# Attention of layer 1: weighted sums formed transposed, once per batch, with the head sums from a second set of matmuls

## The edit

`weigh` runs once for each batch. The values of four heads (32 columns) are now stationary and the turned probabilities of all four tiles of the batch (512 columns) move past them, so that the result comes out transposed, four heads to 32 partitions. A second set of four matmuls of the same size has ones per head as the stationary operand and puts each head's sum on all of the partitions that the division needs it on. `divide` runs once for each batch and writes `attT` itself. `turn_att1` and `copy_attT` are gone, `pT` holds a whole batch, and a few waits and bank numbers follow.

```diff
         k_wide = sb("k_wide", [P, BATCHES, HEADS, KEYS])
-        v_head = sb("v_head", [P, BATCHES, HEADS, HD + 1])
+        v_head = sb("v_head", [P, BATCHES, HEADS, HD])
+        head_ones = sb("head_ones", [P, GROUP, HD])
         ctx_mean = sb("ctx_mean", [CTX, BATCHES])
...
         sc = sb("sc", [P, 3, HEADS, KEYS])
-        pT = sb("pT", [P, 2, SEQ])
-        head_scale = sb("head_scale", [P, 2, HEADS])
-        att = sb("att", [P, 2, TB, D])
+        pT_even = sb("pT_even", [P, TB, SEQ])
+        pT = (pT_even[:, :, :], staged[:, :, 0:SEQ])
+        head_scale = sb("head_scale", [P, SEQ])
         attT = back[:, :, 0, :, :]
...
         N_SMALL_DMAS = 10
-        WEIGHED = (7, 1)
+        WEIGHED, SUMMED = 7, 1
         SCORES = (2, 3, 6)
         ATTENDED0 = (4, 5, 7, 0)
-        PROJECTED = (4, 3, 1, 4)
+        PROJECTED = (4, 3, 6, 4)
         block = ctx.enter_context(nc.Block())
...
                 pe.wait_ge(sem("z_ready_a"), b + 1)
-                if b >= 3:
-                    pe.wait_ge(sem("attT_copied1"), b - 2)
+                if b >= 1:
+                    pe.wait_ge(sem("zT_copied_a"), b)
                 for t in range(TB):
...
-            def weigh(n):
-
-                pe.wait_ge(sem("pT_copied1"), n + 1)
-                if n >= 2:
-                    pe.wait_ge(sem("att_ready1"), n - 1)
-                w = GROUP * (HD + 1)
+            def weigh(b):
+
+                pe.wait_ge(sem("pT_copied1"), TB * (b + 1))
+                if b >= 1:
+                    pe.wait_ge(sem("att_ready1"), b)
+                heads = v_head[:, b, :, :]
                 for c in range(TB):
-                    m = mm(bank[WEIGHED[n % 2]][:, w * c:w * (c + 1)], pT[:, n % 2, P * c:P * (c + 1)],
-                           v_head[:, n // TB, GROUP * c:GROUP * (c + 1), :].rearrange("p h d -> p (h d)"), start=True, stop=True)
+                    mine = slice(GROUP * HD * c, GROUP * HD * (c + 1))
+                    mm(bank[WEIGHED][mine, :], heads[:, GROUP * c:GROUP * (c + 1), :].rearrange("p h d -> p (h d)"), pT[b % 2][:, c, :], start=True, stop=True)
+                for c in range(TB):
+                    mine = slice(GROUP * HD * c, GROUP * HD * (c + 1))
+                    m = mm(bank[SUMMED][mine, :], head_ones[:, :, :].rearrange("p h d -> p (h d)"), pT[b % 2][:, c, :], start=True, stop=True)
                 m.then_inc(sem("weighed1"), 1)
-
-            def turn_att1(b):
-
-                pe.wait_ge(sem("att_ready1"), TB * (b + 1))
-                if b >= 1:
-                    pe.wait_ge(sem("attT_copied1"), b)
-                pe.wait_ge(sem("zT_copied_a"), min(b + 3, BATCHES))
-                for t in range(TB):
-                    m = nc.tensor.transpose(bank[0][:, P * t:P * (t + 1)], att[:, b % 2, t, :], ident[:, :])
-                m.then_inc(sem("att_turned1"), 1)
...
                         mm(bank[3][:, 0:NT], ones_f[:, :], nan_seen[:, :], start=True, stop=True).then_inc(sem("nan_summed"), 1)
-                    if n >= 1:
-                        weigh(n - 1)
+                    if t == 0 and b >= 1:
+                        weigh(b - 1)
                     if t == 0 and b + 1 < BATCHES:
                         turn_a1(b + 1)
+                    if n >= 2:
+                        pe.wait_ge(sem("pT_copied1"), n - 1)
                     if 1 <= n < 5:
...
                     turn_probs1(n)
-                    if t == 2 and b >= 1:
-                        turn_att1(b - 1)
                 output1(0)
-                weigh(NT - 1)
+                weigh(BATCHES - 1)
...
             output1(1)
-            turn_att1(BATCHES - 1)
             output1(2)
...
                     p = slice(KEYS * r, KEYS * (r + 1))
-                    m = s.copy(v_head[p, :, r::GROUP, 0:HD], bank[7][p, :].rearrange("p (b h d) -> p b h d", b=BATCHES, d=HD)[:, :, r::GROUP, :])
+                    m = s.copy(v_head[p, :, r::GROUP, :], bank[7][p, :].rearrange("p (b h d) -> p b h d", b=BATCHES, d=HD)[:, :, r::GROUP, :])
                 m.then_inc(sem("v_head_ready"), 1)
...
                 act.wait_ge(sem("p_turned1"), n + 1)
-                s.copy(pT[:, n % 2, :], bank[4 + n % 2][:, :]).then_inc(sem("pT_copied1"), 1)
-
-            def copy_attT(b):
-                act.wait_ge(sem("att_turned1"), b + 1)
-                s.copy(attT[:, b, :, :].rearrange("p t q -> p (t q)"), bank[0][:, :]).then_inc(sem("attT_copied1"), 1)
+                b, t = divmod(n, TB)
+                if t == 0 and b >= 2:
+                    act.wait_ge(sem("weighed1"), b - 1)
+                s.copy(pT[b % 2][:, :, P * t:P * (t + 1)], bank[4 + n % 2][:, :].rearrange("p (c q) -> p c q", c=TB)).then_inc(sem("pT_copied1"), 1)
...
                         copy_zT1(b + 1)
-                    if t == 3 and b >= 1:
-                        copy_attT(b - 1)
                 copy_pT(NT - 1)
-                copy_attT(BATCHES - 1)
...
                 fill_b1(1)
-                dve.wait_ge(sem("v_cleared"), 1)
+                then_wait(v.memset(head_ones[:, :, :], 0.0))
                 for r in range(GROUP):
-                    m = v.memset(v_head[KEYS * r:KEYS * (r + 1), :, r::GROUP, HD:HD + 1].rearrange("p b h o -> p b (h o)"), 1.0)
+                    m = v.memset(head_ones[KEYS * r:KEYS * (r + 1), r, :], 1.0)
                 m.then_inc(sem("v_head_ready"), 1)
...
                         .then_inc(sem("clipped1"), 1)
-                    if n >= 3:
-                        divide(n - 3)
+                    if t == 2 and b >= 1:
+                        divide(b - 1)
                     if b < 2 and t == 0:
...
                 keep_att1(0)
-                divide(NT - 3)
-                divide(NT - 2)
-
-            def divide(n):
-
-                dve.wait_ge(sem("weighed1"), n + 1)
-                got = bank[WEIGHED[n % 2]][:, 0:HEADS * (HD + 1)].rearrange("p (h d) -> p h d", d=HD + 1)
-                then_wait(v.reciprocal(head_scale[:, n % 2, :], got[:, :, HD]))
-                v.tensor_tensor(att[:, n // TB % 2, n % TB, :].rearrange("p (h d) -> p h d", d=HD), got[:, :, 0:HD],
-                                head_scale[:, n % 2, :].unsqueeze(2).broadcast_to([P, HEADS, HD]), ALU.mult).then_inc(sem("att_ready1"), 1)
+
+            def divide(b):
+
+                dve.wait_ge(sem("weighed1"), b + 1)
+                then_wait(v.reciprocal(head_scale[:, :], bank[SUMMED][:, :]))
+                v.tensor_tensor(attT[:, b, :, :].rearrange("p t q -> p (t q)"), bank[WEIGHED][:, :], head_scale[:, :], ALU.mult)\
+                    .then_inc(sem("att_ready1"), 1)
...
             def keep_att1(b):
-                dve.wait_ge(sem("attT_copied1"), b + 1)
+                dve.wait_ge(sem("att_ready1"), b + 1)
                 mine = attT[:, b, :, :].rearrange("p t q -> p (t q)").bitcast(I32)
...
             add_attention1(0)
-            divide(NT - 1)
+            divide(BATCHES - 1)
             keep_att1(2)
```

## The computation

```python
attn = jnp.einsum('bhqd,bhkd->bhqk', q, k) * scale
attn = jnp.clip(attn, -CLAMP, CLAMP)
attn = jax.nn.softmax(attn, axis=-1)
attn = jnp.where(jnp.any(jnp.isnan(attn)), jnp.asarray(1.0 / Nkv, attn.dtype), attn)
x = jnp.einsum('bhqk,bhkd->bqhd', attn, v).reshape(B, Nq, Cq)
return x @ Wo + bo
```

## The kernel as it stood

| what | value |
|---|---|
| median of the runs | 338.69 us |
| the profiled execution's own time | 338.85 us |
| its span in the profile | 337.1 us |
| TensorE matmuls busy | 291.2 us (86%) |
| VectorE busy | 242.1 us (72%) |
| ScalarE busy | 170.2 us (50%) |
| GpSimd busy | 202.0 us (60%) |
| layer 1's attention loop, by the chain of waits | about 150 us to 192 us of the span |
| mean granted clock of the span | 0.912 of full speed |
| a 128x512 maximum on VectorE (L1507) | 688 ns |

### Profiler output for the unedited kernel

The page is one execution under the profiler, slowest core; times in us unless marked ns, Lnnn a source line. Parts: engine busy times, 40 slices in busy tenths (PEclk is TensorE's granted clock), DMA queues, the critical chain, the costliest instruction groups (busy, mean ns, idle before and its releaser), DMA issues.

```text
span 337.1 us, 7599 instructions
## 1 busy us (share of the span) xinstructions
PE 291.2 (86%) x2042; PEld 234.8 (70%) x2042; DVE 242.1 (72%) x777; ACT 170.2 (50%) x386; POOL 202.0 (60%) x216
## 2 busy tenths in 40 slices
PE   7965958999999999678999999798699999999910
PEld 4832428999999996234676766364399999999900
DVE  3778985977867773459987775557779777777736
ACT  3405354677777773406678703633045666565600
POOL 2363777777775447477995511167777777655520
PEclk9995797999999999959999965959989999999975
DMA  5891123434431110896000000001344343311137
GB/s 163 295 287 43 52 66 115 110 97 109 114 98 52 34 38 7 291 341 177 0 2 1 3 0 0 2 31 50 88 109 119 91 115 103 94 36 33 33 106 270
DMA packets 30420, 31.82 MB, mean 94 GB/s; under 512 B 5814, under 2 KB 21140, under 8 KB 30380
## 3 DMA queue, kind: packets, MB, share of 16 engines
q1 hardware_dynamic: 23676, 20.10, 21.3%
q0 software_dynamic: 4544, 8.54, 7.7%
q10 hardware_dynamic: 2160, 2.69, 2.4%
HBM read 20.52 MB, written 11.70 MB: 96 GB/s over the span
## 4 chain that ended last, share of the span: by engine, by line
PE 61%; DVE 19%; DMA 6%; ACT 6%; issue 4%; POOL 2%; DVEq 1%; ACTq 1%; POOLq 0%
PE bank L683 20%; PE bank L695 18%; PE bank L745 4%; PE bank L728 3%; DMA back<-contrib 3%; PE bank L505 3%; PE bank L794 2%; PE bank L673 2%; DMA contrib<-y_out,xs 2%; PE bank L791 2%; ACT row L940 2%; PE bank L734 2%; DVE hid L1441 1%; DMA x_sb<-in_x 1%; PE bank L620 1%
## 5 line engine op out<-in xcount | busy, mean ns | idle before, releaser
L424 POOL DMA_INDIRECT contrib<-y_out,xs x78 | 78.5, 1007 | 43.4 <-ACT y_out L987 33.0
L683 PE MATMUL bank<-xT,staged 128*128 128x128 f32 x624 | 85.9, 282 | 1.8 <-DVE staged L1431 1.2
L695 PE MATMUL bank<-w,hid 128*128 x624 | 83.4, 277 | 1.7 <-ACT hid L982 1.6
L436 POOL DMA_INDIRECT sent<-row,slot x64 | 63.0, 984 | 31.6 <-issue 18.8
L683 PEld LDWEIGHTS bank<-xT,staged 128*128 128x128 f32 x624 | 78.7, 198 | 2.4 <-ACT xT L976 1.3
L695 PEld LDWEIGHTS bank<-w,hid 128*128 128x128 f32 x624 | 75.9, 192 | 3.2 <-issue 3.0
L1441 DVE TENSOR_TENSOR hid<-bank,staged 128x512 f32<-128x512 f32 x78 | 53.9, 691 | 27.4 <-PE bank L683 25.5
L982 ACT ACTIVATE hid<-hid 128x512 f32<-128x512 f32 x78 | 49.2, 631 | 38.6 <-DVE hid L1441 37.7
L1431 DVE COPY staged<-table 128x646 f32 (+1 forms) x78 | 43.7, 560 | 10.0 <-issue 5.6
L505 PE MATMUL bank<-nothing 128*128 128x512 bf16 x170 | 47.7, 426 | 1.1 <-DVE nothing L1120 1.1
L987 ACT ACTIVATE y_out<-y_raw,xs 128x128 f32<-128x128 f32 x78 | 31.3, 401 | 19.7 <-DVE y_raw L1451 15.3
(11 more groups left out here) (241 smaller groups left out, 368.1 us busy)
## 6 DMA issues: line engine op xcount, KB each, us to landing
xs<-sent SPq DMA_DIRECT2D x78, 66.0 KB, 2.0
table<-in_L_ffn_fc_w SPq DMA_DIRECT2D x1, 2048.0 KB, 8.6
back<-contrib SPq DMA_DIRECT2D x8, 256.0 KB, 4.7
back<-contrib ACTq DMA_DIRECT2D x8, 256.0 KB, 5.5
table<-in_L_ffn_we SPq DMA_DIRECT2D x1, 2048.0 KB, 12.0
contrib<-y_out,xs POOLq DMA_INDIRECT x78
sent<-pad_tile SPq DMA_DIRECT2D x18, 66.0 KB
sent<-row,slot POOLq DMA_INDIRECT x64, 2.3
```

The costliest lines, as they stand in the source:

```text
L424: pool.indirect_dma_start(out=contrib[l], out_offset=bass.IndirectOffsetOnAxis(ap=xs[:, j, AT_DEST:AT_DEST + 1].bitcast(I32), axis=0), in_ ...
L436: pool.indirect_dma_start(out=sent[l], out_offset=bass.IndirectOffsetOnAxis(ap=slot[:, k, TB * b + t:TB * b + t + 1], axis=0), in_=row[:, ...
L683: m = mm(bank[2 + h][:, P * f:P * (f + 1)], staged[:, j % STAGED, P * f:P * (f + 1)], xT[:, h, :], start=True, stop=True)
L695: m = mm(bank[4 + h][:, 0:D], hid[:, h, P * f:P * (f + 1)], w2[:, one(e), f, :].rearrange("p o d -> p (o d)"), start=(f == 0), stop=(f == ...
```

## Forecast, written ahead of the run

The prediction took TensorE to bound the loop, with VectorE taking back its gain. It added nothing for the loop and 3.8 us behind it (2.8 last burst, about 1 division) to 338.7, giving 342.5 us, range 335 to 356 us.

## On the chip

The edit cost 1.8% of the run time.

The changed kernel takes 344.96 us (median of four runs, 344.21 to 346.38), where the kernel before took 339.72 us beside it. The ratio is 1.018, with a 95% interval of 1.011 to 1.025: slower, and not noise, though whether by more than 2% is open. The profiled execution took 344.81 us, its span is 343.1 us.

The account below looks back on a forecast made before the run.

Parts of the forecast that it names:

- TensorE bounds the loop before; column groups overlap as row groups did: Attention loop: waits lie mostly on TensorE; eight calls, 6.9 us in a line, overlap 2.7 times to about 2.6 us a batch.
- The reciprocal's price from two short ones: VectorE's division: from 204 ns for 8 elements and 248 ns for 16, 5.5 ns an element, about 2.9 us for 512.
- The loop stays within 2 us of today's: Attention loop: VectorE needs about 10.3 us a batch, as long as now, taking back TensorE's gain; loop within 2 us.
- Behind the loop 3.8 us more: After the loop: last burst 5.2 us at half clock, 2.8 us more; long division before batch 2's projection, about 1 us more.
- The side on which the time could have been clearly slower: Column groups don't overlap: 6.9 us a burst, about 3 us net for three batches, 11 us behind, about 359 us; slower 0.28.
- The gain that was expected on TensorE: Attention loop: the burst replaces 3.6 us of `weigh` and 0.44 to 0.47 us of `turn_att1`, gaining about 1.5 us a batch.

## Looking back

### Why the prediction was right in its total and wrong in its parts

The main cause of the slowdown (5.2 us by the medians, 6.0 us by the traces' spans): the reciprocal of the head sums is now taken of 128x512 elements once a batch, 3.35 us on VectorE, in place of four of 128x16 elements at 0.25 us. With a copy of the same size in its place (and so without the division) the changed kernel took 337.85 us, 7.1 us less and level with the kernel before; with four such reciprocals added to the kernel before and nothing else it took 349.34 us, 9.5 us more.

- **TensorE bounds the loop before; column groups overlap as row groups did.** Right in kind, and the burst (the eight matmul calls of a batch) was put too high: 2.6 us a batch were forecast from row groups that overlapped 2.7 times, and 1.9 us were measured, 3.6 times. The Trainium skill, page "TensorE: Matmul & The Clock Gate", section "Part 3: Packing small matmuls — row/col tiling", gives 2.38 times for three column tiles of 512; the trace agrees that column tiles overlap, and four of them come closer to their number than that ratio does.
- **The reciprocal's price from two short ones.** The forecast was 5.5 ns an element, 2.9 us for 512. Measured were 949, 1751 and 3352 ns for 128, 256 and 512, 6.3 ns an element, while a copy of 512 takes 689 ns. So the term was mis-sized by 0.45 us a time (carried on to 512 elements, the two short rows give 2.98 us and not 2.9). The Trainium skill, page "VectorE: DVE Perf Modes", section "First, the fixed hardware budget", says that a reciprocal repeats its divide step eight times. The rows show a reciprocal of 512 elements at 4.9 times a copy's duration, and no count of steps.
- **The loop stays within 2 us of today's.** This is the step that failed. VectorE's work was added up to 10.3 us a batch, found equal to the present pace, and the loop entered the sum with nothing. From batch 1's first turn of probabilities to batch 3's the kernel before took 9.8 us a batch, and the changed kernel 10.9 us with VectorE busy for 9.7 us of them. What the sum left out is that a tile's chain also runs through GpSimd, ScalarE and TensorE: behind a long reciprocal GpSimd ran dry for up to 4.4 us. The last turn of probabilities came 3.7 us later. Whether the length of the one instruction matters beside the work itself stays open: with the division cut in halves at two tiles, 0.3 us more work a batch, the one traced loop was 3.2 us shorter, but the median of the runs, 344.83 us, stood where it stands with the division whole.
- **Behind the loop 3.8 us more.** The stretch from the last turn of probabilities to the router's first turn grew by 1.3 us (15.4 to 16.6 us). The last burst was put at 5.2 us, 2.8 us more than what it replaced; it took 2.5 us, 0.2 us less than that, as TensorE's clock came back to full speed within it (its first set took 1.7 us, its second 0.9 us). The long division was put at about 1 us more; TensorE stood 2.8 us for it. The three projections took 1.4 us less than before (10.7 and 9.3 us), above all batch 1's, which ran at full clock (3.9 and 2.2 us). The errors have opposite signs.
- **The side on which the time could have been clearly slower,** column groups that don't overlap, didn't come about. With half of the burst's matmuls left out the kernel stood at 1.018 times the kernel before, where it stands with them. (The time given for this side, 359 us, lay outside the range that was stated, which ended at 356 us.)

The total of 342.5 us came close to 344.96 us because too much was charged to the last burst and nothing to the loop, where 3.7 us arose. The errors cancelled in part, and that was luck.

The gain that was expected on TensorE, 1.5 us a batch, was there as work (from 4.0 to 1.9 us) and hardly as time. With the copy in the reciprocal's place TensorE waits for ScalarE, from 164 to 195 us 7.5 us for exponentials and 12 us in its weight loads for copies, and the loop is where it was before the change: from batch 1's first turn of probabilities to batch 3's it took 9.7 us a batch, and 9.8 us before.

### What to carry to other kernels

Before a small result is spread over a wide tile so that a later step can be one instruction, price what is done on the wide tile by its elements per partition, and take the price of slow operations such as the reciprocal from rows, at more than one length if there are any. An engine whose work per round comes to just the present pace is not free: it is the new bound, and every engine behind it waits. When taking work off the busiest engine, ask which engine is next. Here, even with the reciprocal replaced by a copy, the loop took 9.7 us a batch with TensorE waiting for ScalarE, and 9.8 us when TensorE was the limit, so the relief of TensorE had next to nothing to win.

### What the runs showed of the hardware

- Four f32 matmuls with 32 stationary columns each, to four groups of output partitions, and 512 moving columns took about 1.0 us together, two such sets 1.9 us; one f32 matmul of 128 stationary and 512 moving columns took 0.86 us (all at full clock).
- VectorE's reciprocal took 204 ns for 8 elements per partition, 248 for 16, 949 for 128, 1751 for 256 and 3352 for 512; read from SBUF 512 took 3343 ns.
- TensorE's granted clock behind the loop moved with the change. In the kernel before it was 0.50 (1.2 GHz) from 196 to 208 us, with TensorE busy throughout, and batch 1's projection took 3.9 us. In the changed kernel it fell between 192 and 194 us, in which TensorE was busy for 0.6 us, was 0.50 from 194 to 202 us and 1.00 (2.4 GHz) from 204 to 208 us, with TensorE busy without a gap from 198.4 to 207.1 us; the same projection took 2.2 us there, as it did with the copy in the reciprocal's place. Why full clock came back some 5 us earlier in the changed kernel isn't shown.
